# Key and value projections of a cross-attention in four column tiles of 32 instead of the full array

**Profile.** One profiled execution on the slowest core, in us unless ns is written; L12 is line 12 of the kernel. 1 busy time (PEld: TensorE's weight loads), 2 busy tenths in 40 slices (PEclk: granted clock), 3 DMA queues, 4 the chain that ended last, 5 costly groups with the idle time before them and its releaser, 6 DMA issues.

```text
span 407.6 us, 13727 instructions
## 1 busy us (share of the span) xinstructions
PE 389.7 (96%) x5216; PEld 265.1 (65%) x5216; DVE 231.0 (57%) x717; ACT 305.4 (75%) x408; POOL 14.1 (3%) x25
## 2 busy tenths in 40 slices
PE   7889699999999999999999999999999988999995
PEld 5756357675767667575767667575766656667663
DVE  1968756473838466473847557473847554366111
ACT  2687548787878787787878787787887864787993
POOL 9400000000000000000000000000000000000000
PEclk9999989999999999999999999999999996999999
DMA  7783616362634526172543616172543615025000
GB/s 238 193 288 154 224 55 238 104 253 87 242 126 163 205 91 238 57 278 73 227 141 149 219 73 242 53 290 78 212 156 136 232 54 226 21 93 209 7 7 8
DMA packets 20960, 62.52 MB, mean 153 GB/s; under 512 B 4938, under 2 KB 10954, under 8 KB 20938
## 3 DMA queue, kind: packets, MB, share of 16 engines
q1 hardware_dynamic: 20218, 61.32, 40.3%
q10 hardware_dynamic: 720, 0.89, 0.7%
HBM read 13.73 MB, written 0.82 MB: 36 GB/s over the span
## 4 chain that ended last, share of the span: by engine, by line
PE 87%; DVE 6%; issue 3%; POOL 2%; ACT 1%; DVEq 0%; ACTq 0%; POOLq 0%
PE psum L523 35%; PE psum L508 26%; PE psum L466 13%; PE psum L461 11%; PE psum L472 2%; POOL selectors L363 2%; DVE k_raw L731 1%; ACT probs L434 1%; DVE k_cent L745 1%; DVE v_biased L767 1%; DVE values L774 1%; DVE k_high L745 1%; DVE q_sum L885 1%; DVE k_parts L899 0%; POOL selectors L356 0%
## 5 line engine op out<-in xcount | busy, mean ns | idle before, releaser
L434 ACT ACTIVATE probs<-psum 128x800 f32<-128x800 f32 x384 | 293.2, 840 | 83.7 <-PE psum L508 83.7
L523 PE MATMUL psum<-probs,values 128*32 128x200 f32 x3072 | 158.5, 340 | 0.7 <-issue 0.7
L508 PEld LDWEIGHTS psum<-query_bd,k_parts 64*128 64x128 f32 x1536 | 97.5, 189 | 48.8 <-ACT probs L434 30.4
L523 PEld LDWEIGHTS psum<-probs,values 128*32 128x32 f32 x3072 | 87.6, 110 | 63.1 <-ACT probs L434 30.4
L508 PE MATMUL psum<-query_bd,k_parts 64*128 64x200 f32 x1536 | 121.5, 289 | 4.7 <-issue 3.0
L731 DVE TENSOR_SCALAR_CACHE_REDUCE k_raw<-psum,bk_sb 128x512 f32<-128x512 f32 (+1 forms) x48 | 34.4, 719 | 85.3 <-PE psum L461 85.2
L466 PE MATMUL psum<-wv_sb,keyT 128*128 128x129 f32 x384 | 59.8, 294 | 0.5 <-DVE v_biased L767 0.5
L461 PE MATMUL psum<-keyT,wk_mixed 128*128 128x512 f32 (+1 forms) x96 | 51.2, 618 | 3.8 <-DVE k_raw L731 3.8
L466 PEld LDWEIGHTS psum<-wv_sb,keyT 128*128 128x128 f32 x384 | 48.2, 193 | 7.3 <-DVE v_biased L767 0.8
L774 DVE TENSOR_SCALAR values<-v_biased,keep 128x128 f32<-128x128 f32 x192 | 43.4, 283 | 6.9
L767 DVE TENSOR_TENSOR v_biased<-psum,bv_sb 128x384 f32<-128x384 f32 x64 | 35.0, 547 | 0.0
(11 more groups left out here) (61 smaller groups left out, 96.6 us busy)
## 6 DMA issues: line engine op xcount, KB each, us to landing
k_parts<-k_high SPq DMA_DIRECT2D x120, 180.5 KB, 2.2
k_parts<-k_low SPq DMA_DIRECT2D x120, 180.5 KB, 2.2
keyT<-in_ctxT SPq DMA_DIRECT2D x15, 722.0 KB, 4.2
query_rep<-k_parts SPq DMA_DIRECT2D x16, 200.0 KB, 2.3
x_sb<-in_x SPq DMA_DIRECT2D x1, 800.0 KB
out<-x_sb SPq DMA_DIRECT2D x16, 50.0 KB
values<-in_xT ACTq DMA_DIRECT2D x1, 600.0 KB, 6.7
keyT<-in_ctxT SPq DMA_DIRECT2D x2, 256.0 KB, 4.0
```

What stands on the lines that cost most here:

```text
L434: nc.scalar.activation(probs[:, u % PROB_SLOTS], scores_ps[:, u % SCORE_SLOTS, :, 0:QCOLS], ACT.Exp, scale=SCALE).then_inc(probs_ready, 1)
L508: mm = nc.tensor.matmul(scores_ps[:, u % SCORE_SLOTS, j, n * TCOLS:(n + 1) * TCOLS], k_parts[rows, parity, t, kt * P:(kt + 1) * P], query_ ...
L523: mm = nc.tensor.matmul(o_ps[c * VCOLS:(c + 1) * VCOLS, half * PCOLS:(half + 1) * PCOLS], values[:, parity, kt, half * HALF_PAIRS + c, :], ...
```

**Timings so far.**

| | before |
|---|---|
| time, median of 3 | 408.69 us |
| profiled execution: its own time, its span | 409.39 us, 407.6 us |
| mean granted clock | 0.986 |
| TensorE busy (matmuls) | 389.7 us, 96% |
| TensorE weight loads | 265.1 us, 65% |
| ScalarE busy | 305.4 us, 75% |
| VectorE busy | 231.0 us, 57% |
| chain of waits: L523, L508, L466, L461 | 35%, 26%, 13%, 11% |

**Reference program.**

```python
Q = relu(queries @ Wq + bq); K = relu(keys @ Wk + bk); V = relu(values @ Wv + bv)   # keys = values = ctx
scores = einsum('hbqd,hbkd->hbqk', Qh, Kh) / dh ** 0.5
scores = where(key_mask[None, :, None, :] == 0.0, NEG, scores)    # keys whose sum is 0
attn = softmax(scores, axis=-1) * q_mask[None, :, :, None]
out = einsum('hbqk,hbkd->hbqd', attn, Vh)                         # back to [b, q, D]
return out + queries
```

**Modification.** Each projection matmul on the full 128x128 array becomes four, each with 32 of the 128 weight columns (keys: columns of `wk_mixed`; values: 32 keys of the transposed context), the same moving data, and its own 32 partitions of the same PSUM bank. `VCOLS` is 32. Nothing else is changed; the value products (L523) have this tile shape already.

```diff
             def project_keys(bank, parity, c):
 
                 end = min((c + 1) * BANK, SK)
-                return nc.tensor.matmul(bank[:, 0:end - c * BANK], wk_mixed[:], keyT[:, parity, c * BANK:end],
-                                        start=True, stop=True)
+                for m in range(0, P, VCOLS):
+                    mm = nc.tensor.matmul(bank[m:m + VCOLS, 0:end - c * BANK], wk_mixed[:, m:m + VCOLS],
+                                          keyT[:, parity, c * BANK:end], start=True, stop=True)
+                return mm
 
             def project_values(bank, parity, g, n):
-                kt = g * VGROUP + n
-                return nc.tensor.matmul(bank[:, n * VW:(n + 1) * VW], keyT[:, parity, kt * P:(kt + 1) * P],
-                                        wv_sb[:], start=True, stop=True)
+
+                at = (g * VGROUP + n) * P
+                for m in range(0, P, VCOLS):
+                    mm = nc.tensor.matmul(bank[m:m + VCOLS, n * VW:(n + 1) * VW],
+                                          keyT[:, parity, at + m:at + m + VCOLS], wv_sb[:], start=True, stop=True)
+                return mm
```

**Estimate beforehand.** The prediction took TensorE, busy without a gap in mid-kernel, as the bound. 19 us from removed changes of shape, less 2 us for starting and closing batches, gave 408.7 - 17 = 391.7, say 392 us, range 386 to 412.

**After the run.** The kernel now needs 4.2% less time.

The kernel with the change takes 391.31 us (median of four, 391.01 to 393.31) against 409.0 us of the kernel before beside it: ratio 0.958, interval 0.954 to 0.962, 17.7 us faster. The profiled execution after has a span of 389.4 us against 407.6, 18.2 us less, at the same mean clock (0.987 and 0.986).

A forecast was written before the change was run, and what follows sets the result against it.

The forecast's parts named there:

- a block pays a fixed price, the change of shape: On TensorE in mid-kernel, each block seems to pay 0.15 to 0.2 us for the change of the array's shape.
- The term of 0.18 us for each of 105 blocks: No change of shape between projection and value products: about 0.18 us less in seven of eight cycles per batch, 19 us.
- fit of a fixed part to two blocks: Value group (0.87 us) and key chunk (1.06 us): 0.76 to 0.83 ns per column plus a fixed 0.21 to 0.25 us.
- four tiles share the streaming fully: In the value products, eight records in flight throughout were taken to tell that four tiles stream fully at once.
- The 2 us taken off for the edges of batches: Starting and closing batches, where ScalarE or VectorE paces a cycle, were to take 2 us off the saving.
- The way to the other side, a floor under short records: Column-tile records 42 ns apart at least: value group 1.0 us, 0.13 more, kernel 417 us; chance of slower 0.27.
- sum of 17 us: Whole kernel: 19 us saved on blocks less 2 us for starting and closing batches, 408.7 to 391.7 us.

**Why the prediction was right in its sum, and where its steps were off.**

The main cause of the 17.7 us (409.0 to 391.3) is that a cycle of TensorE, which was busy without a gap in mid-kernel, has one change of the array's shape less, worth some 0.15 of the 0.2 us that each cycle got shorter: scores use tiles of 64 by 128, the projection used all 128 by 128, the value products use 128 by 32, and now projection and value products are of one shape. The cycle with a value group went from 2.87 to 2.66 us, that with a key chunk from 3.05 to 2.86.

**The step "a block pays a fixed price, the change of shape" held for some seven tenths of it.** With the projections moved between two units of scores, where no neighbour has their shape, the tiles saved 0.06 us a cycle (3.04 to 2.98); between two units of value products, where both have it, 0.35 (3.01 to 2.66). The same tiles, the same columns, six times the saving: neighbours decide. The full array costs 0.14 to 0.18 us more a cycle for one further change (2.87 to 3.01 or 3.04, with a key chunk 3.05 to 3.20 or 3.23), the tiles of 32 0.16 each (2.66 with two, 2.98 with four). The Trainium skill, "TensorEngine Tiling (Array Packing)", Tiling Modes, Key Properties, says that changing the tiling mode, and not just the tile, drains TensorE. These timelines agree that each change has a price, 0.14 to 0.18 us here; they don't show the drain itself.

**The prediction gave the whole fixed price to the change of shape; a part is the tiles' own.** With tiles of 64, unlike both neighbours, a value group cost 0.81 and not 0.87 us and the kernel took 403.65 us. Tiles of 32 between two units of scores saved as much. So of the 0.21 us some 0.15 are the neighbour's and 0.06 the tiles' own. What that part is isn't settled; it is about the same for six weight loads of a block and for two (0.06 and 0.05 us), so it doesn't look like a sum over loads.

**The term of 0.18 us for each of 105 blocks was a bit small.** The cycles measured 0.19 to 0.21, some 21 us in sum. The prediction's own fit of a fixed part to two blocks had given 0.21 to 0.25 us (0.28 at the lower of its two rates per column), and it took less, from the value products. That four tiles share the streaming fully it read from eight records in flight in one window of 0.02 us, which doesn't tell it, as a record's length holds its latency; the 28 ns from one tile record of 129 columns to the next do.

**The 2 us taken off for the edges of batches were too few, and a stall gave half of the loss back.** The opening, up to the first transposes of outputs, saved 1.17 us where its 17 blocks would give over 3: TensorE waits there for VectorE to read a key chunk, 4.16 us where it was 3.83, and more of the work behind this wait ran at the lower clock level. A loop batch saves 1.14 of its 1.4 us: VectorE's copy of the previous outputs ends at 147.27, and the first value products, free of their own work sooner, wait and start at 147.38. That is some 3 us over eleven loop batches. So the edges took some 5 us and not 2. Against it, the stall where TensorE leaves the loop shrank: 2.98 us idle and some 7 us at the lower clock level before, 2.02 and 3.4 us after, so 2.6 us of the 18.2 us of span are no saving of matmuls at all. The prediction didn't see that stall. Its sum of 17 us came within 1 us of the 17.7 by luck in part: blocks 2 us too small, edges 3 us too small and a stall left out cancel.

**The way to the other side, a floor under short records, didn't come.** The fear was that tile records can't follow faster than the 42 ns of the value products, whatever their columns. 24 records of 129 columns took 0.68 us, 28 ns each. At the 0.83 ns a column that the 42 ns stand for (200 columns, four tiles at once), 129 columns are 27 ns: the 42 ns were streaming. The Trainium skill, "TensorEngine Tiling (Array Packing)", Performance Considerations, Instruction Overhead, gives an overhead of about 60 cycles for each matmul, by estimate 25 ns at 2.4 GHz; the 28 ns lie just above that. No run here shows the overhead; tiles with fewer columns than these might meet it.

What stays open is the size of the stall behind the loop. It made that batch 6.2 us longer than a loop batch before the change, 3.6 after it, and only 0.8 with the key chunks alone in tiles, where the clock stayed at 1.00. The idle time has no releaser in the profile. The loading of code is the nearest suspect: in each of these three traces a packet of the DMA queue for instructions (q8) starts 2.3 to 3.1 us before TensorE resumes, and this queue moved 17 packets before the change and 21 after it, where only TensorE's program grew. That is argued from traces and not shown, as no run took the stall apart.

**What to carry to other kernels.**

Where TensorE has no gaps, write down the array's shape of each block in the order of issue and count the changes: each cost 0.14 to 0.18 us here, and a block that doesn't need the full array's shape can take over its neighbour's at no cost in streamed columns. Place such blocks so that like stands by like: the same tiles saved 0.06 us beside unlike neighbours and 0.35 between two like ones. Judge it by starts of blocks in mid-kernel, not by the total: what a stall behind a loop cost changed by over 5 us between kernels whose code differs only in the projections' matmuls. And a saving on the pacing engine is worth less where another engine is close behind: here waits for VectorE kept some 3 of 21 us in the loop batches, and more in the opening.

**What was not expected of the hardware.**

The stall behind the loop is followed by the lower clock: TensorE idled 2.98 us, and the granted clock then was 0.50 in the windows from 338 to 344 us; after 2.02 us of idle it was low for 3.4 us; after 0.54 us, with only the key chunks in tiles, it did not fall. And a projection in two tiles of 64 is already 0.06 us cheaper than on the full array (0.81 against 0.87 us for a value group), as much as four tiles of 32 save beside unlike neighbours.
